# Clearing the query stack on GpSimd, issuing a third of the first stacking from it, and spreading the first experts' additions

**Profile.** The page is one execution under the profiler, slowest core; times in us unless marked ns, Lnnn a source line. Parts: engine busy times, 40 slices in busy tenths (PEclk is TensorE's granted clock), DMA queues, the critical chain, the costliest instruction groups (busy, mean ns, idle before and its releaser), DMA issues. The chain is left out here.

```text
span 521.8 us, 15201 instructions; the slowest of 8 cores (512.3 to 521.8 us)
## 1 busy us (share of the span) xinstructions
PE 438.5 (84%) x5981; PEld 257.1 (49%) x5981; DVE 389.8 (75%) x853; ACT 336.7 (65%) x625; POOL 317.7 (61%) x311
## 2 busy tenths in 40 slices
PE   1567899989899987998857889899994888999975
PEld 1222455555556654555533666666683674434421
DVE  5825698888889977799847798888929769765674
ACT  3336587877678867686427889898974136555542
POOL 1114688878778867686712978787994000055686
PEclk9867799999999999899968999999997989999999
DMA  4276356555555566433000111111000100021120
GB/s 116 66 172 176 108 153 167 171 176 164 158 160 147 145 180 163 123 102 106 3 2 24 42 42 44 42 42 42 1 1 1 45 22 0 1 91 62 61 80 21
DMA packets 35915, 44.63 MB, mean 86 GB/s; under 512 B 5930, under 2 KB 27236, under 8 KB 35844
## 3 DMA queue, kind: packets, MB, share of 16 engines
q1 hardware_dynamic: 28388, 37.23, 24.3%
q10 hardware_dynamic: 7456, 6.43, 5.0%
HBM read 34.59 MB, written 9.05 MB: 84 GB/s over the span
## 5 line engine op out<-in xcount | busy, mean ns | idle before, releaser
L530 DVE TENSOR_REDUCE mx<-P 128x16 bf16<-128x1024 f32 x64 | 77.4, 1209 | 23.5 <-PE P L267 21.7
L899 POOL TENSOR_TENSOR HL<-HS,HH 128x1024 f16<-128x1024 f32 x36 | 81.3, 2262 | 17.1 <-ACT HH L864 15.9
L469 POOL TENSOR_TENSOR zh<-ES 128x512 f32<-128x512 f32 x64 | 82.0, 1282 | 10.8 <-ACT ES L404 10.6
L1480 POOL TENSOR_TENSOR f_hl<-f_ac,f_hh 128x512 f16<-128x512 f32 x32 | 40.7, 1289 | 61.3 <-ACT f_hh L1423 61.3
L404 ACT ACTIVATE ES<-P 128x1024 f32<-128x1024 f32 x64 | 65.5, 1023 | 10.0 <-PE P L277 8.9
L755 PE MATMUL P<-WH,HH 128*128 128x128 f16 x288 | 51.2, 223 | 8.1 <-DVE XT L1060 8.1
L862 ACT ACTIVATE HS<-P,WR 128x512 f32<-128x512 f32 x72 | 51.3, 712 | 6.2 <-PE P L739 6.0
L478 POOL TENSOR_TENSOR VV<-v,rz 128x256 f32<-128x256 f32 x64 | 39.7, 621 | 25.3 <-DVE rz L542 21.6
L864 ACT ACTIVATE HH<-P,WR 128x512 f16<-128x512 f32 x72 | 51.7, 718 | 0.0
L457 POOL TENSOR_TENSOR x<-xg,x 128x512 f16<-128x512 f32 x16 | 18.6, 1163 | 53.7 <-ACT x L351 49.2
L755 PE MATMUL P<-WL,HH 128*128 128x128 f16 x288 | 51.2, 223 | 0.0
(11 more groups left out here) (355 smaller groups left out, 1302.2 us busy)
## 6 DMA issues: line engine op xcount, KB each, us to landing
qk_scratch<-qk SPq DMA_DIRECT2D x32, 256.0 KB, 4.0
QM<-qk_scratch SPq DMA_DIRECT2D x192, 32.0 KB
KS<-qk_scratch ACTq DMA_DIRECT2D x48, 128.0 KB
WR<-in_experts SPq DMA_DIRECT2D x9, 514.5 KB, 3.5
xg<-in_xT SPq DMA_DIRECT2D x16, 256.0 KB, 4.7
cg<-in_ctxT SPq DMA_DIRECT2D x16, 256.0 KB, 4.9
spreadW<-comb_dram SPq DMA_DIRECT2D x26, 128.0 KB, 2.9
WR<-in_experts SPq DMA_DIRECT2D x8, 384.0 KB, 4.3
```

Source lines behind the costliest of these rows:

```text
L469: nc.gpsimd.tensor_tensor(zh[:, n % ZRING], e[:, :, 0:L // 2], e[:, :, L // 2:L], ALU.add).then_inc(halved, 1)
L530: nc.vector.tensor_reduce(mx[:, n % 2], S[n % 2].rearrange("p u (h l) -> p (u h) l", l=L), AX.X, ALU.max).then_inc(maxed, 1)
L899: nc.gpsimd.tensor_tensor(HL[:, n % 2, hs], HS[:, n % 2, hs], HH[:, n % 2, hs], ALU.subtract).then_inc(low_done, 1)
L1480: nc.gpsimd.tensor_tensor(hl[:, n % RH, :], product(n), hh[:, n % RH, :], ALU.subtract).then_inc(lo, 1)
```

**Old kernel.**

| | us |
|---|---|
| median of 3 runs | 528.11 |
| the profiled execution: own time | 523.56 |
| its span, slowest core | 521.8 |
| spans of the 8 cores | 512.3 to 521.8 |
| granted TensorE clock of the 8 cores | 0.940 to 0.956 |
| busy PE / DVE / ACT / POOL | 438.5 / 389.8 / 336.7 / 317.7 |
| GpSimd's last constant ends | 2.04 |
| VectorE's last constant ends | 9.56 |
| PE idle before L755, ended by DVE XT L1060 | 8.1 |

**Reference program.**

```python
q, k, v = layernorm(x) @ Wq + bq, ctx @ Wk + bk, ctx @ Wv + bv      # 16 heads of 8
sm = softmax(einsum('nlhd,nshd->nlhs', q, k) / sqrt(8), axis=1)
x = x + tanh(g_xattn[0]) * (einsum('nlhs,nshd->nlhd', sm, v) @ Wo + bo)
# first experts: gates from a global top-k over 8 experts x 8192 tokens
h = gelu(xf @ W1[e] + b1[e]); y = h @ W2[e] + b2[e]
out = sum_e gate[e] * y[e] + shared(xf)
```

**Patch.** GpSimd clears the first three quarters of QM at the end of the constants' stage; VectorE clears the last quarter where it cleared all. In the first group, GpSimd issues the four copies of the third variant and SyncE the other eight. In the experts' stage, the additions of slots 5, 6, 7 and 8 each wait for one more finished half of HL (29, 30, 31, 32); before, slot 6 waited for 28 and slot 7 for 32. Slot 11 is added after slot 15.

```diff
+CLEARED = 3 * QG * TG
@@ attention: SyncE, stack(j)
-                need(sp, stacked[p], STACK * (j // 2))
+                need(sp, stacked[p], stacked_upto(j - 2))
...
-                for var_, half in enumerate((0, 1, 0)):
+                for var_, half in list(enumerate((0, 1, 0)))[:2 if j == 0 else 3]:
@@ PE, score(n)
-                    pe.wait_ge(stacked[p], STACK * (j // 2 + 1))
+                    pe.wait_ge(stacked[p], stacked_upto(j))
+                    if j == 0:
+                        pe.wait_ge(first_stacked, 16 * HQ)
@@ GpSimd
+            def stack_first():
+                pool.wait_ge(qk_stored, 32)
+                pool.wait_ge(zeroed, 1)
+                src = scratch[0, 0, 0].rearrange("(g h d) t -> h d g t", g=QG, h=HQ)
+                for hh in range(HQ):
+                    a = 64 + DH * hh
+                    nc.gpsimd.dma_start(QM[a:a + DH, 0, :, hh, :], src[hh]).then_inc(first_stacked, 16)
...
                 if t == 0 and has(i + 2):
                     c_low(i + 2)
+                    if i == -1:
+                        stack_first()
@@ VectorE
-            nc.vector.memset(QM[:].rearrange("p a b c d -> p (a b c d)").bitcast(I32), 0).then_inc(zeroed, 1)
+            nc.vector.memset(QM[:].rearrange("p a b c d -> p (a b c d)").bitcast(I32)[:, CLEARED:], 0).then_inc(zeroed, 1)
@@ first_ffn
-        AHEAD = {1: [0], 2: [1], TURN + 1: [2, 3, 4, 5, 6], TURN + 2: [7, 8, 9, 14, 10, 11], TURN + 3: [15, 12, 13],
+        AHEAD = {1: [0], 2: [1], TURN + 1: [2, 3, 4, 5, 6], TURN + 2: [7, 8, 9, 14, 10], TURN + 3: [15, 11, 12, 13],
                  TURN + 4: [16], TURN + 5: [17]}
-        LOWS_FIRST = {6: TURN + 1, 7: TURN + 3}
+        LOWS_FIRST = {5: 2 * TURN + 5, 6: 2 * TURN + 6, 7: 2 * TURN + 7, 8: 2 * TURN + 8}
...
-                    dve.wait_ge(added, TPG * (ORDER.index(11) + 1))
+                    dve.wait_ge(added, TPG * (ORDER.index(10) + 1))
...
-                        dve.wait_ge(low_done, 2 * LOWS_FIRST[m] + 2)
+                        dve.wait_ge(low_done, LOWS_FIRST[m])
@@ shared_constants, at the end of GpSimd's part
+            nc.gpsimd.memset(QM[:].rearrange("p a b c d -> p (a b c d)").bitcast(I32)[:, 0:CLEARED], 0)
```

More of the change, by code:

```diff
@@ L64 @@
 x1_logits x1_seen x_hi x_lo ctx_summed e_ctx_loaded f_gated_early f_u_copied d_folded bias_done biased
-d_filled f_comb_turned f_comb_out f_comb_stored f_spread0 f_spread1 f_spread2 f_spread3 e_cv_out1 e_normed1 d_prepared d_sums_out e_cv e_cv_out e_stats e_x3_seen e_x_out e_xn_turned f_c_done
+d_filled first_stacked f_comb_turned f_comb_out f_comb_stored f_spread0 f_spread1 f_spread2 f_spread3 e_cv_out1 e_normed1 d_prepared d_sums_out e_cv e_cv_out e_stats e_x3_seen e_x_out e_xn_turned f_c_done
 """.split()
@@ L94, in own, with attention @@
     return 0 <= j < GO
-def attention(nc, sem, P, W, xg, cg, X, SC, STATS, WR, WH, WL, WFH, WFL, ins, scratch):
+def attention(nc, sem, P, W, xg, cg, QM, X, SC, STATS, WR, WH, WL, WFH, WFL, ins, scratch):
     with ExitStack() as ctx:
@@ L108, in attention @@
         v32 = sb("v32", [128, VRING, NBG, HB, 2, DH], F32)
-        QM = sb("QM", [96, 2, QG, HQ, TG], F16)
         KS = sb("KS", [96, 2, QG, TG], F16)
@@ L128, in attention @@
         qk_stored, stacked = sem("qk_stored"), [sem("stacked0"), sem("stacked1")]
+        first_stacked = sem("first_stacked")
         scored, maxed = sem("scored"), sem("maxed")
@@ L152, in steps, with stacked_upto @@
                     body(i, t, TPG * i + t)
+        def stacked_upto(j):
+            return STACK * (j // 2 + 1) - (16 * HQ if j % 2 == 0 and j >= 0 else 0)
         def tile(n):
@@ L1736, in columns, with shared_constants @@
     return found, at
-def shared_constants(nc, sem, P, W, xg, cg, ins):
+def shared_constants(nc, sem, P, W, xg, cg, QM, ins):
     at_a, n_a = columns(LAID_A)
@@ L1898, in program @@
                 cg = early.enter_context(nc.sbuf_tensor("cg", [128, 2, TG], F32))
-                shared_constants(nc, sem, P, W, xg, cg, ins)
-                attention(nc, sem, P, W, xg, cg, X, SC, STATS, WR, WH, WL, WFH, WFL, ins, scratch.ap())
+                QM = early.enter_context(nc.sbuf_tensor("QM", [96, 2, QG, HQ, TG], F16))
+                shared_constants(nc, sem, P, W, xg, cg, QM, ins)
+                attention(nc, sem, P, W, xg, cg, QM, X, SC, STATS, WR, WH, WL, WFH, WFL, ins, scratch.ap())
             XH, XL = of_first("XH", [128, TO], F16), of_first("XL", [128, TO], F16)
```

**Forecast.** The prediction took VectorE as the bound at the start. It summed 3.3 + 0.7 + 0.8 = 4.8 us, so 528.1 - 4.8 = 523.3 us, range 518.5 to 527.5.

**Outcome.** Change in run time: -0.73%.

Over 9 runs each the kernel takes 520.53 us in the median, 525.70 us before. The ratio is 0.9927, with a 95% interval of 0.9897 to 0.9956: about 0.7% faster, within 2%. The medians are over all runs and the ratio over fast ones alone, which leaves out runs such as the one of 554.9 us before.

A forecast was written before the change was run, and what follows sets the result against it.

The forecast's parts named there:

- The start: Start of the kernel, before the first scores: 3.3 us from moving the clearing plus 0.7 us from sharing the copies.
- The clearing off VectorE: Start of the kernel: VectorE free 5.16 us earlier, scaling of first queries near 19.4 instead of 22.69, 3.3 us gained.
- none of VectorE's operations to be held up: Constants' stage: small VectorE operations keep their usual length beside GpSimd's clearing, as seen beside a 0.30 us clearing.
- GpSimd fits in front of the attention: Constants' stage: GpSimd's 6,144 elements take at most 7.2 us, from 2.04 to 9.3, before VectorE's last constant at 9.56.
- The shared issue of copies: First group: eight copies on SyncE save up to 1.4 us if GpSimd's four land as soon; counted as 0.7 us.
- The additions: Experts' stage: 2 to 5 additions of 0.27 us slip between GpSimd's operations, slot 14's and PE come earlier; 0.8 us.
- All of the gain should last to the end: Whole kernel: the 4.8 us all lie ahead of dependent stages, so they should last to the end.

**Why the prediction was right, and where its steps were not.**

The prediction was a gain of 4.8 us, 0.9%, with the kernel within 2% of before. Measured were 0.73% (0.44% to 1.03%), or 3.8 us of 525.7, and 5.2 us between the medians. The time itself came out at 520.5 us and not 523.3, as the forecast started from 528.1 us, the median of three runs, where nine gave 525.7. The main cause is the start: VectorE no longer clears the whole query stack ahead of the first queries. With the start changed alone the ratio was 0.9952 (0.9917 to 0.9988), about 2.5 us; with the additions changed alone it was 0.9972 (0.9938 to 1.0007), which can't be told from no change.

That the total came so near is partly luck. The start was forecast at 4.0 us and brought the first scores 2.3 us forward; the experts' stage was forecast to lose 0.8 us and lost 2.8, and the second layer, forecast unchanged, gave 2.3 back.

**The clearing off VectorE, forecast 3.3 us.** The mechanism was right and the size half. The scaling of the first queries began at 22.70 us in the mean before and at 21.14 after, 1.6 us. The step that failed is the one that expected none of VectorE's operations to be held up by GpSimd's clearing: that clearing of 5.21 us held a cast of VectorE (a copy to another type) so that it took 4.77 us instead of 0.23, and VectorE's constants ended at 11.41 us instead of 9.57, which gives 1.8 us back. Cut into 24 pieces, the same clearing left the cast at 0.36 us. The mistake was to read a row of the second layer as if it spoke for all of VectorE's operations. There operations on two tensors kept their 0.17 us beside a clearing, which says nothing of casts, and that clearing lasted just 0.30 us, so it could not have shown a long hold:

```profile
412.89 0.17 DVE L1538 TENSOR_TENSOR gap<-gap 128x8 f32<-128x8 f32 x1
412.94 0.30 POOL L1485 MEMSET seg_e<- 128x256 f32 x1
413.09 0.17 DVE L1540 SCALAR_TENSOR_TENSOR spread<-gap,spread 128x8 f32<-128x8 f32 x1
```

The Trainium skill, "SBUF — State Buffer", section "Who interferes with whom", sorts them just so: copies, casts and `tensor_scalar`, where their operands meet its conditions, can use the ports that VectorE shares with GpSimd, while an operation with two SBUF inputs contends with a GpSimd instruction that reads SBUF and not with one that only writes it. The trace agrees on both sides: 4.77 us for the cast, and 0.56 us, as before, for the difference of two tensors beside the 24 short clearings.

**GpSimd fits in front of the attention.** This held: it ended at 7.21 us, under the bound of 9.3.

**The shared issue of copies, forecast 0.7 us.** In the two profiles compared it is 0.68 us (8.62 to 7.94 from first copy to first scores), but over eight profiles it averages 0.4 us, and with all twelve copies back on SyncE the kernel was as fast, as far as the interval tells (0.9930, 0.9891 to 0.9968). The Trainium skill, "DMA: Bandwidth & Descriptors", section "Issuing engines are not separate DMA queues", says that issuing from several engines saves only the time to issue. These runs fit: SyncE's issue fell by 1.4 to 1.9 us, depending on the core (5.44 to 3.58 on core 3), and the time from the first copy to the first scores by no more than that.

**The additions, forecast 0.8 us.** A slot is one set of experts' weights on half of a core's tokens; VectorE adds each slot's result, and PE may not write the result of slot 16 before slot 14's was added, nor that of slot 17 before slot 15's. The net can't be called right or wrong, 0.28% or 1.5 us with an interval that includes none, and the way there was wrong. It was forecast that additions slip in between GpSimd's operations; with these waits beside the changed start, and slot 11 still added before slot 15, the experts' stage fell by just 0.6 us in the mean (139.6 to 139.0). It fell to 136.8 us with slot 11 after slot 15, because slot 15 was then added earlier: PE had waited 5.0 to 5.8 us for it on seven of eight cores, and with the full change it waited not at all on six and 2.9 us on two. The prediction had left that wait out. On the core whose trace it read (core 0) PE waited 7.5 us for slot 14, and VectorE, not PE, closed the stage; on the other seven PE waited at most 2.1 us for slot 14 and 2.8 to 5.1 us for slot 15, and its last products came late.

**All of the gain should last to the end.** The prediction took this from the place of the edits ahead of dependent stages. For the additions it failed. The second layer grew from 109.86 to 112.18 us in the mean: on six of eight cores PE had stood idle for 3.80 us at the border and began the layer at 1.2 GHz, its first 16 sums taking 3.43 us instead of 1.85. With 12 more filler products, which nobody reads and which keep PE busy at that border, the layer was back at 109.33 us and the ratio was 0.9886 (0.9854 to 0.9917), an interval that still overlaps the full change's.

**What to carry to other kernels.**

Work moved to a quiet engine is not free of the engine that it was taken from: ask which operations of the other run beside it and whether those very kinds were seen to keep their length beside work as long as yours; if not, cut it into short instructions. When a change makes an engine end its stage earlier, look at the clock with which it starts the next one, and size anew the filler products that keep it up. And read the stage on every core before naming what closes it: the slowest core of one execution can be the odd one.

**What the runs showed of the hardware.**

- One GpSimd clearing of 5.21 us held a cast of VectorE until it ended, and what stood behind the cast with it; 24 of about 0.27 us each held the cast for 0.1 us more than its 0.23. Beside those 24, a difference of two tensors kept its 0.56 us and a scaling of one column its 0.15 us, while a scaling of 128 columns took 0.32 us instead of 0.22.
- An idle time of 3.80 us was followed by 1.2 GHz on six cores with the full change, whose second layers then took 112.7 to 112.9 us; idle times of 1.85 us by 2.4 GHz on the four cores that had them with 26 fillers. Between, at 1.5 to 1.9 us, both were seen: core 2 of the full change came back slow after 1.53 us, core 0 of the kernel before at 2.4 GHz after 1.86 us. And it is no fixed rule on the upper side: with SyncE issuing all the copies, core 1 stood idle for 3.80 us, its first 16 sums took 1.85 us, and its second layer took 110.3 us.
- The issue of a 32 KB copy by SyncE took 0.34 us on some cores and 0.45 us on others (4.09 and 5.44 us for twelve); GpSimd took 2.35 us for four, 0.59 us each.
